# Attention and a gated step on one core: the two-part split of the values by halves of the tokens, in other periods

## What was changed

The two casts and the two subtractions of a pair's values are divided otherwise: not one head each for all tokens, but 8 of the 16 token tiles each for both heads. The buffers of the two heads become one with an axis for the head. The first cast needs only the first half of the projection. The casts stand at r = 18 and r = 26, between the two exponentials of the period, where they stood at the end of r = 25 and r = 26. GpSimd's first subtraction comes before the normalisation of block 1 and the second behind it, where both came behind it; VectorE's wait before it overwrites a half of `values_full` is for the subtraction of that half.

```diff
-        values_hi = [[sb(f"values_hi{i}{e}", [P, T, 2 * DH], F32R) for e in range(2)] for i in range(2)]
-        values_lo = [[sb(f"values_lo{i}{e}", [P, T, DH + 1], F32R) for e in range(2)] for i in range(2)]
+        values_hi = [sb(f"values_hi{i}", [P, 2, T, 2 * DH], F32R) for i in range(2)]
+        values_lo = [sb(f"values_lo{i}", [P, 2, T, DH + 1], F32R) for i in range(2)]
...
+        def both_heads(h):
+
+            return values_full[:, 8 * h:8 * h + 8, :].rearrange("p t (e d) -> p e t d", e=2)
...
-            def value_lo(p, e):
-                pool.wait_ge(v_hi, 2 * p + e + 1)
-                nc.gpsimd.tensor_tensor(values_lo[p % 2][e][:, :, 0:DH], values_full[:, :, e * DH:(e + 1) * DH],
-                                        values_hi[p % 2][e][:, :, 0:DH].bitcast(F32), ALU.subtract).then_inc(v_lo, 1)
+            def value_lo(p, h):
+                pool.wait_ge(v_hi, 2 * p + h + 1)
+                t = slice(8 * h, 8 * h + 8)
+                nc.gpsimd.tensor_tensor(values_lo[p % 2][:, :, t, 0:DH], both_heads(h),
+                                        values_hi[p % 2][:, :, t, 0:DH].bitcast(F32), ALU.subtract).then_inc(v_lo, 1)
...
                 normalise(4 * p)
+                if p < LAST:
+                    value_lo(p + 1, 0)
+                    pool.wait_ge(v_lo, 2 * p + 3)
                 normalise(4 * p + 1)
                 if p < LAST:
-                    for e in range(2):
-                        value_lo(p + 1, e)
+                    value_lo(p + 1, 1)
                     pool.wait_ge(v_lo, 2 * p + 4)
...
-            def value_hi(p, e):
-                act.wait_ge(aux_free, full(("value", p, 1)))
+            def value_hi(p, h):
+                act.wait_ge(aux_free, full(("value", p, h)))
                 if p > 1:
                     act.wait_ge(pv_done, 2 * S * (p - 1))
-                nc.scalar.copy(values_hi[p % 2][e][:, :, 0:DH], values_full[:, :, e * DH:(e + 1) * DH]).then_inc(v_hi, 1)
+                nc.scalar.copy(values_hi[p % 2][:, :, 8 * h:8 * h + 8, 0:DH], both_heads(h)).then_inc(v_hi, 1)
...
+                if p < LAST and r in (18, 26):
+
+                    value_hi(p + 1, (r - 18) // 8)
                 if 2 * q + 4 < STEPS:
                     exp(2 * q + 4)
                     cast(2 * q + 4)
...
-                if p < LAST and r in (25, 26):
-                    value_hi(p + 1, r - 25)
...
-                if h == 0 and p > 0:
-
-                    ve.wait_ge(v_lo, 2 * p)
+                if p > 0:
+
+                    ve.wait_ge(v_lo, 2 * p - 1 + h)
```

More of the change, by code:

```diff
@@ L301, in set_values @@
                 for e in range(2):
-                    nc.gpsimd.memset(values_hi[i][e][:, :, DH:2 * DH].bitcast(F32), 1.0).then_inc(values_set, 1)
-                    nc.gpsimd.memset(values_lo[i][e][:, :, DH:DH + 1].bitcast(F32), 0.0).then_inc(values_set, 1)
-            def value_lo(p, e):
-                pool.wait_ge(v_hi, 2 * p + e + 1)
-                nc.gpsimd.tensor_tensor(values_lo[p % 2][e][:, :, 0:DH], values_full[:, :, e * DH:(e + 1) * DH],
-                                        values_hi[p % 2][e][:, :, 0:DH].bitcast(F32), ALU.subtract).then_inc(v_lo, 1)
+                    nc.gpsimd.memset(values_hi[i][:, e, :, DH:2 * DH].bitcast(F32), 1.0).then_inc(values_set, 1)
+                    nc.gpsimd.memset(values_lo[i][:, e, :, DH:DH + 1].bitcast(F32), 0.0).then_inc(values_set, 1)
+            def value_lo(p, h):
[3 more added lines that the diff above has]
+                                        values_hi[p % 2][:, :, t, 0:DH].bitcast(F32), ALU.subtract).then_inc(v_lo, 1)
             def normalise(k):
@@ L345, in _ @@
                                   vec[:, 4:4 + P].unsqueeze(1).to_broadcast([P, T, P])).then_inc(consts_set, 1)
-            for e in range(2):
-                value_lo(0, e)
+            for h in range(2):
+                value_lo(0, h)
             pool.wait_ge(v_lo, 2)
@@ L419, in _ @@
                 keys_queries_hi(0, c)
-            for e in range(2):
-                value_hi(0, e)
+            for h in range(2):
+                value_hi(0, h)
             for g in range(3):
@@ L707, in pv_half @@
                         e = r ^ swap
-                        ins = nc.tensor.matmul(ps[0:rows, PV + e, :], v[p][e][half[r], jt, :],
+                        ins = nc.tensor.matmul(ps[0:rows, PV + e, :], v[p][half[r], e, jt, :],
                                                pr[half[r], g % 4, e * CH:(e + 1) * CH],
@@ L739, in pv_whole @@
                     hi, lo = (a[:, g % 4, e * CH:(e + 1) * CH] for a in (probs_hi, probs_lo))
-                    nc.tensor.matmul(ps[:, PV + e, :], values_hi[p][e][:, jt, :], hi, start=False, stop=False)
-                    nc.tensor.matmul(ps[0:DH + 1, PV + e, :], values_lo[p][e][:, jt, :], hi, start=False, stop=False)
-                    ins = nc.tensor.matmul(ps[:, PV + e, :], values_hi[p][e][:, jt, :], lo, start=False, stop=jt == T - 1)
+                    nc.tensor.matmul(ps[:, PV + e, :], values_hi[p][:, e, jt, :], hi, start=False, stop=False)
+                    nc.tensor.matmul(ps[0:DH + 1, PV + e, :], values_lo[p][:, e, jt, :], hi, start=False, stop=False)
+                    ins = nc.tensor.matmul(ps[:, PV + e, :], values_hi[p][:, e, jt, :], lo, start=False, stop=jt == T - 1)
                     if e == 0 and jt == T - 1:
```

## What the kernel has to compute

```python
# x: (2048, 128); 16 heads of 64; all float32
h = layernorm(x)
q, k, v = split_heads(h @ W_w.T + W_b)
out = softmax(q @ k.T * 64 ** -0.5) @ v          # each head: 2048 x 2048 scores
x = x + layernorm(merge_heads(out) @ out_w.T + out_b)
z = layernorm(x)
f = sigmoid(z @ wf.T + in_c @ uf.T + bf)         # i likewise, g with tanh
c = f * in_c + i * g
y = x + layernorm(tanh(z @ wo.T + c @ uo.T + bo))
```

## Where the time went without the edit

| | |
|---|---|
| median of 3 runs | 1528.19 us (1528.01 to 1529.13) |
| profiled execution | 1525.72 us, span 1523.1 us |
| granted TensorE clock, mean | 0.986 |
| busy: PE, DVE, ACT, POOL | 97%, 91%, 75%, 12% |
| chain that ended last: PE, DVE, issue, ACT | 90%, 4%, 2%, 2% |
| cast of the values (`values_hi`, L410) | 16, 1042 ns median |
| subtraction of the values (`values_lo`, L307) | 16, 41.0 us busy, 2565 ns mean |
| low part of the probabilities (`probs_lo`, L537) | 512, 647.0 us busy, 1264 ns mean |
| exponential (`probs`, L397) | 512, 526.1 us busy, 1028 ns mean |

### Profiler output for the unedited kernel

The page is one execution under the profiler, slowest core; times in us unless marked ns, Lnnn a source line. Parts: engine busy times, 40 slices in busy tenths (PEclk is TensorE's granted clock), DMA queues, the critical chain, the costliest instruction groups (busy, mean ns, idle before and its releaser), DMA issues.

```text
span 1523.1 us, 31098 instructions
## 1 busy us (share of the span) xinstructions
PE 1470.2 (97%) x12673; PEld 1257.8 (83%) x12673; DVE 1387.4 (91%) x1483; ACT 1145.6 (75%) x1161; POOL 189.8 (12%) x139
## 2 busy tenths in 40 slices
PE   5799999999999999999999999999999999999985
PEld 3498898898889898898889898888878889898753
DVE  7799999999999999999999999999999999999765
ACT  1487887877888788878878778887788787887861
POOL 3100020000200011000200002000110002000333
PEclk9799999999999999999999999999999999999997
DMA  1002222022222211222220222221112222221110
GB/s 40 7 1 9 9 15 8 4 8 9 15 9 10 8 12 5 9 11 8 16 8 4 8 9 15 9 11 6 13 6 8 10 9 9 14 52 7 7 7 28
DMA packets 19549, 17.25 MB, mean 11 GB/s; under 512 B 10128, under 2 KB 15760, under 8 KB 19408
## 3 DMA queue, kind: packets, MB, share of 16 engines
q1 hardware_dynamic: 19408, 15.28, 19.2%
HBM read 5.71 MB, written 1.05 MB: 4 GB/s over the span
## 4 chain that ended last, share of the span: by engine, by line
PE 90%; DVE 4%; issue 2%; ACT 2%; DMA 0%; POOL 0%; SPq 0%; POOLq 0%; DVEq 0%; ACTq 0%
PE ps L708 44%; PE ps L681 30%; PE ps L750 7%; PE ps L829 6%; DVE chunk_max L516 2%; ACT probs L397 1%; PE ps L895 1%; DVE chunk_max L626 1%; PE ps L780 1%; ACT probs_hi L404 1%; DVE stats L472 0%; PE ps L787 0%; PE ps L668 0%; DVE probs_lo L537 0%; PE ps L918 0%
## 5 line engine op out<-in xcount | busy, mean ns | idle before, releaser
L537 DVE TENSOR_TENSOR probs_lo<-probs,probs_hi 128x1024 fp32r<-128x1024 f32 x512 | 647.0, 1264 | 75.6 <-ACT probs_hi L404 64.2
L397 ACT ACTIVATE probs<-ps 128x1024 f32<-128x1024 f32 x512 | 526.1, 1028 | 245.6 <-PE ps L681 241.2
L516 DVE TENSOR_REDUCE chunk_max<-ps 128x2 f32<-128x1024 f32 x496 | 603.3, 1217 | 2.9 <-PE ps L750 2.8
L404 ACT CAST probs_hi<-probs 128x1024 fp32r<-128x1024 f32 x512 | 537.7, 1050 | 19.5 <-PE ps L708 3.4
L681 PE MATMUL ps<-staged 64*128 64x512 f32 x3072 | 478.0, 404 | 4.8 <-ACT probs L397 4.8
L708 PE MATMUL ps<-probs_hi,values_hi 64*128 64x512 f32 x2040 | 451.9, 404 | 0.4 <-ACT numer L447 0.4
L708 PE MATMUL ps<-probs_lo,values_hi 64*128 64x512 f32 x2040 | 437.9, 389 | 0.0
L708 PE MATMUL ps<-probs_hi,values_lo 64*65 64x512 f32 x2040 | 437.9, 390 | 0.0
L681 PEld LDWEIGHTS ps<-staged 64*128 64x128 f32 x3072 | 319.2, 186 | 53.9 <-ACT probs L397 17.7
L708 PEld LDWEIGHTS ps<-probs_lo,values_hi 64*128 64x128 f32 x2040 | 227.7, 184 | 60.8 <-issue 0.2
L708 PEld LDWEIGHTS ps<-probs_hi,values_hi 64*128 64x128 f32 x2040 | 226.9, 185 | 24.8 <-issue 5.8
(11 more groups left out here) (86 smaller groups left out, 479.7 us busy)
## 6 DMA issues: line engine op xcount, KB each, us to landing
recip<-recip SPq DMA_DIRECT2D x31, 256.0 KB, 11.2
wp<-in_w_pair_dram SPq DMA_DIRECT2D x8, 257.0 KB, 2.7
x_first<-in_x_dram SPq DMA_DIRECT2D x4, 256.0 KB, 4.4
max_rows<-minus_max SPq DMA_DIRECT2D x64, 2.0 KB
out_dram<-xn SPq DMA_DIRECT2D x4, 256.0 KB, 2.3
ffn<-in_w_ffn_dram SPq DMA_DIRECT2D x1, 832.0 KB, 12.9
wo<-in_w_out_dram SPq DMA_DIRECT2D x8, 64.0 KB, 1.9
sums<-numer SPq DMA_DIRECT2D x31, 4.0 KB, 2.0
```

What stands on the lines that cost most here:

```text
L397: nc.scalar.activation(probs[:, g % 2, :].rearrange("p (b c) -> p b c", c=CH), ps[:, SC:SC + 2, :], ACT.Exp, scale=SCALE).then_inc(probs_r ...
L404: nc.scalar.copy(probs_hi[:, g % 4, :], probs[:, g % 2, :]).then_inc(hi_ready, 1)
L516: nc.vector.tensor_reduce(chunk_max[:, k % 2, :, t, c], ps[:, a:a + 2, :], AX.X, ALU.max).then_inc(aux_free, 2)
L537: nc.vector.tensor_tensor(probs_lo[:, g % 4, :], probs[:, g % 2, :], probs_hi[:, g % 4, :].bitcast(F32), ALU.subtract).then_inc(lo_ready, 1)
```

## Forecast, written ahead of the run

TensorE, busy 97% of the span, was taken to bound the kernel. From 1528.2 us, 4.6 us saved and 1.0 us added for the moved subtractions gave 1524.6 us, range 1522.4 to 1527.9.

## Timing with the edit

About level: a run takes 0.41% less time than it did.

| | before | after |
|---|---|---|
| median | 1528.52 us (13 runs, 1526.15 to 1532.99) | 1522.32 us (13 runs, 1520.53 to 1525.80) |
| profiled execution, span | 1525.72 us, 1523.1 us | 1523.26 us, 1521.3 us |
| granted TensorE clock, mean | 0.986 | 0.984 |
| chain that ended last: PE, DVE, issue, ACT | 90%, 4%, 2%, 2% | 94%, 3%, 1%, 1% |

The changed kernel takes 0.9959 of the time of before (95% interval 0.9952 to 0.9967): 6.3 us less, between 5.0 and 7.3.

The account below looks back on a forecast made before the run.

Parts of the forecast that it names:

- A cast costs nothing in the idle time of a period with an output projection: ScalarE, between that period's two exponentials: a 1.05 us cast fits idle time of 1.30 and 0.89 us, costing nothing.
- two late exponentials: ScalarE, behind the casts at their old places: moving both casts removes these delays; no separate size was given.
- The excess: Seven steps from the second projection period took 18.54 us against 17.88; removing 0.66 us in seven pairs saves 4.6 us.
- Each moved subtraction: GpSimd, at two places with idle time: ends near the next low part's start, costing 0.15 us a pair, 1.0 in all.
- Sum: Whole kernel: 1528.2 - 4.6 + 1.0 = 1524.6 us.
- The way to a slower kernel: VectorE late two periods after the first projection period: another 0.66 us excess, old one stays, 1532.8 us; slower chance 0.08.

## Afterwards

### Why the prediction missed low on the gain

The change makes the kernel 0.41% faster, 1528.5 to 1522.3 us. The main cause, 0.54 of 0.76 us in each of 7 pairs: GpSimd's subtractions of the values no longer draw out VectorE's subtraction of the probabilities (its low part, 1.62 and 1.88 us beside them before, 1.23 us now). With the casts at their old places and GpSimd's subtractions cut to a sixteenth, the kernel took 1524.3 us. With ScalarE's casts left at their new places and GpSimd's subtractions held back until they met two low parts again, it took 1528.5 us, as before the change. The remaining part, 0.22 us a pair, is the exponential that stood behind a cast on ScalarE.

- *A cast costs nothing in the idle time of a period with an output projection.* Right. The step there is 3.43 us instead of 2.54 because TensorE also does the projection, and after the cast 0.37 us of ScalarE's idle time are still left.
- *Without the casts at their old places two late exponentials go away.* Right in the trace, 0.43 us each, but small in effect. The first was made good in the long step that came next (2.96 + 2.99 us against 2.53 + 3.43), and half of the second in the next step (2.33 against 2.54).
- *The excess is 0.66 us a pair, partly the late exponential and for the rest VectorE's backlog.* The mechanism is right and the term a little small. It was read by setting the stretch from 1280.41 us against the one behind the first projection period, in one pair. The other pairs give 0.71 to 0.84 us by the same reading, and the steps from r = 25 to r = 29 before and after give 0.76 us, so 5.3 us in place of 4.6. The prediction did not say how it parts; it is 0.22 us for the exponential and 0.54 for VectorE (19.48 to 18.94 us with GpSimd's subtractions cut to a sixteenth, and on to 18.72 with the casts moved as well).
- *Each moved subtraction ends within a few tenths of the next low part's start and still costs, 0.15 us a pair and 1.0 us in all.* The place came out as said (one ends at 1281.27, and the low part starts at 1281.18); the charge is the step that failed. It is zero: at all 14 places the low part of the probabilities beside the moved subtraction takes 1.23 us, as alone, and no step differs there by over 0.01 us in the mean. It could have been worked out from the trace of before (rows behind this list). There, a subtraction that had to let a low part finish ended 2.26 us behind it (1282.84 + 1.21 = 1284.05, and 1283.55 + 2.76 = 1286.31), and a low part that had to let a subtraction finish ended 1.09 us behind that (1285.51 + 1.89 = 1287.40). A subtraction fits between two low parts if their ends are at least 2.26 + 1.09 = 3.35 us apart. In the period of a projection they are 3.42 us apart, and it just fits. In an ordinary step they are 2.54 us apart, and 0.81 us must be lost; with the casts moved and the subtractions held back, the first low part beside one took 2.04 us, 0.81 more than 1.23. At the old place, where a late exponential set the ends 2.96 us apart, 0.39 us was lost (1.62 us). So a late exponential had left GpSimd some room, and that is why holding the subtractions back with the casts gone cost more than the old places did.
- *Sum.* With 5.3 in place of 4.6 and zero in place of 1.0 the sum is 1528.5 - 5.3 = 1523.2 us. The measured median is 1522.3: 2.3 us below the forecast, and 0.1 us below the range, which is far less than the interval of the gain is wide. Of the measured 6.3 us (5.0 to 7.3) the steps account for 5.3. The rest lies within the interval, and no trace shows a place for it.
- *The way to a slower kernel*, the subtraction of the first projection period leaving VectorE late for the turn and the normalisation two periods on, did not come about: the seven steps behind that period take 17.80 to 17.88 us in every pair, as before.

The rows of before that the distances are taken from, in the period of the first projection and at the second subtraction:

```profile
1235.80 1.22 DVE L537 TENSOR_TENSOR probs_lo<-probs,probs_hi 128x1024 fp32r<-128x1024 f32 x1 [0.17 <-ACT probs_hi L404]
...
1239.21 1.23 DVE L537 TENSOR_TENSOR probs_lo<-probs,probs_hi 128x1024 fp32r<-128x1024 f32 x1 [0.45 <-ACT probs_hi L404]
...
1282.84 1.21 DVE L537 TENSOR_TENSOR probs_lo<-probs,probs_hi 128x1024 fp32r<-128x1024 f32 x1
```

Why low parts drawn out at r = 26 and 27 cost TensorE time at r = 28 is read from VectorE's timeline. The low part and the fold of the maxima take 1.13 us each of VectorE, start to start, out of a step of 2.54 us, so it makes good less than 0.3 us a step. In the kernel before, the low part of the second exponential of r = 27, with the row of maxima just ahead of it, started 0.81 us later behind that exponential than in the changed kernel, and so did the fold behind it, for whose bank TensorE waited at r = 28: two of its products started 0.68 us apart instead of 0.23. The wait follows the lateness through the kernels that were run. With only the first cast and subtraction moved VectorE was 0.55 us late and the products stood 0.42 us apart; with the subtractions held back 1.03 us late and 0.94 us apart; with the subtractions cut to a sixteenth 0.16 us late and 0.23 us apart, as in the changed kernel. So here TensorE bore some 0.3 to 0.4 us of lateness and waited for the rest (an estimate: 0.81 - 0.45, 0.55 - 0.19 and 1.03 - 0.71 us, the lateness less what the distance of the products grew by). GpSimd's normalisation, which runs there too, has no part in it: in the pair shown it drew out no low part before (1.22 us at 1290.93 us), where TensorE waited, and drew one out to 2.02 us in the changed kernel (at 1288.77 us), where TensorE did not. That the row of maxima is what makes r = 28 the place was not tried.

The Trainium skill says of such a collision, on the page SBUF — State Buffer, section "Who interferes with whom", that a VectorE instruction with both inputs in SBUF contends with a GpSimd instruction that reads SBUF, and that whichever came first keeps the other out altogether. The traces agree: wherever GpSimd's subtraction and a low part met and one was kept out, it ended 1.07 to 1.09 us (VectorE) or 2.25 to 2.28 us (GpSimd) behind the other's end, and the addition to `attn`, with one input in PSUM, took 0.68 us beside a subtraction (at 1278.90 us) as elsewhere.

### What to carry to other kernels

Where GpSimd reads SBUF in a loop whose VectorE operation has both inputs in SBUF, take the distance between the ends of two such VectorE operations and see whether the GpSimd operation fits in it; if it fits only in the few longer steps (here 3.35 us needed, 3.42 against 2.54 to be had), put it there. What it cost at the other places did not show as idle time of VectorE but as a longer duration of single instructions, and TensorE paid for it a step or two later, where it needed a bank from VectorE. When a change moves a producer and its consumer at once, hold the consumer back at its old time with the producer moved: here that took the gain back, though the producer's own delay was what one saw first. Then see whether the old collision has come back at its old size; here it was larger (1.86 us drawn out against 1.05), so the run shows the cause, and the size comes from the kernel with the subtraction cut.

### What the runs showed that was not expected

A smaller case of the same collision comes and goes within one kernel. In r = 13 or close behind it GpSimd normalises a block, once a transfer has landed. In the trace of before, in pair 1 and in pair 2 (the first pair is pair 0), VectorE's low part beside it, and TensorE behind the second:

```profile
317.11 1.40 DVE L537 TENSOR_TENSOR probs_lo<-probs,probs_hi 128x1024 fp32r<-128x1024 f32 x1 [0.16 <-ACT probs_hi L404]
```

```profile
494.51 2.27 DVE L537 TENSOR_TENSOR probs_lo<-probs,probs_hi 128x1024 fp32r<-128x1024 f32 x1 [0.20 <-ACT probs_hi L404]
```

```profile
497.96 1.16 PE L829 MATMUL ps<-wp,xnT 64*128 64x128 f32 x16 [0.35 <-DVE chunk_max L516]
```

Where it takes 1.40 us or less the long step of r = 14 lasts 4.33 us, and where it takes 2.27 TensorE waits and the step lasts 4.94 (in pairs 1 to 6 of all six traces 2.26 to 2.31 us, and 4.92 to 5.03). In pairs 1 to 6 the short form came twice in the trace of before, not at all in that of after, and once in each of the four others. That is 1.3 us by which the two profiled executions differ less than they would: from the first exponential to the last they take 1413.43 and 1410.03 us, a difference of 3.4 us, where 5.3 was to be expected; the remaining 0.6 us is spread over other steps. Such chances may be part of why the 13 runs of one kernel scatter over 5 to 7 us, which single traces cannot show. What sets the phase in a given pair was not tried.
